# GNN kernel on one core: last pass turns sums back first, inverse deviations kept, placing picks ahead of the low copy

**Trace summary.** How to read it: one execution, slowest core, us unless ns; L and a number is a source line. 1 busy time by engine, 2 the same in 40 slices (tenths; PEclk the granted TensorE clock), 3 DMA queues, 4 the chain that set the end, 5 groups by cost and what they waited for, 6 DMA issues and landing times. The chain is left out here.

```text
span 3220.8 us, 66969 instructions
## 1 busy us (share of the span) xinstructions
PE 1841.5 (57%) x9618; PEld 1106.1 (34%) x9618; DVE 2484.1 (77%) x11593; ACT 2048.2 (64%) x4831; POOL 2209.6 (69%) x2285
## 2 busy tenths in 40 slices
PE   7996666479999996888888883333333332000000
PEld 6884444345555553444444441111111111000000
DVE  8996999999999995888989986455556666555554
ACT  7995877468888883888888873264546401444443
POOL 6777777067777775677777765676666665777776
PEclk9998999889999995778878875555555555555555
DMA  4310444167777774788878875666667633222221
GB/s 143 110 25 20 117 114 114 47 171 212 210 215 214 216 205 100 199 208 202 214 199 216 216 187 125 162 187 181 175 154 207 161 91 79 69 70 68 73 74 53
DMA packets 736782, 467.28 MB, mean 145 GB/s; under 512 B 411287, under 2 KB 622546, under 8 KB 736728
## 3 DMA queue, kind: packets, MB, share of 16 engines
q1 hardware_dynamic: 636084, 321.23, 36.8%
q0 software_dynamic: 75296, 92.22, 12.6%
q10 hardware_dynamic: 25348, 53.33, 5.4%
HBM read 271.38 MB, written 197.86 MB: 146 GB/s over the span
## 5 line engine op out<-in xcount | busy, mean ns | idle before, releaser
L1708 POOL DMA_INDIRECT rows_H<-tab,at_H x424 | 403.9, 952 | 214.6 <-DVE at_H L1761 110.4
L1009 POOL DMA_INDIRECT rec<-edge_x,pos x392 | 394.1, 1005 | 151.0 <-issue 133.0
L1211 POOL DMA_INDIRECT rows_M<-x_ext,at_M x400 | 378.2, 946 | 170.1 <-issue 101.9
L1983 POOL DMA_INDIRECT out_x<-res_L,to_L x384 | 373.7, 973 | 118.7 <-issue 105.1
L1729 ACT ACTIVATE node_H<-node_H,mean,M2n 125x64 f32<-125x64 f32 x800 | 273.6, 426 | 256.6 <-issue 150.5
L1869 PE MATMUL zT_H<-ident,z_H 128*64 128x128 f32 x496 | 150.5, 407 | 444.4 <-issue 351.4
L903 PE MATMUL gps<-table,hiT 125*128 125x400 bf16 x1568 | 307.2, 334 | 1.9 <-ACT table L950 1.1
L380 POOL DMA_INDIRECT edge_x<-in_x,x_at x196 | 204.4, 1043 | 70.2 <-issue 58.8
L563 POOL DMA_INDIRECT edge_x<-in_x,x_at x196 | 189.5, 967 | 67.6 <-issue 59.4
L2000 ACT ACTIVATE std_L<-M_L,coef 128x2 f32<-128x2 f32 x192 | 56.7, 295 | 275.9 <-DVE M_L L2062 275.9
L368 DVE TENSOR_SCALAR ohc<-iota,lo 128x400 bf16<-128x400 f16 x784 | 216.7, 318 | 0.0
(11 more groups left out here) (346 smaller groups left out, 6217.7 us busy)
## 6 DMA issues: line engine op xcount, KB each, us to landing
tab<-given_M SPq DMA_DIRECT2D x98, 384.0 KB
hibc_f<-dst_hi_rows SPq DMA_DIRECT2D x98, 256.0 KB
hibc<-hi_rows SPq DMA_DIRECT2D x98, 256.0 KB
srcbc<-src_rows SPq DMA_DIRECT2D x98, 256.0 KB
tab<-given_M SPq DMA_DIRECT2D x98, 256.0 KB
own<-given_M SPq DMA_DIRECT2D x98, 256.0 KB
own_L<-own SPq DMA_DIRECT2D x192, 128.0 KB
x_ext<-wide SPq DMA_DIRECT2D x100, 241.5 KB
```

Source lines behind the costliest of these rows:

```text
L1009: pool.indirect_dma_start(out=d.rec, out_offset=bass.IndirectOffsetOnAxis(ap=pos[:, s, j:j + 1], axis=0), in_=edge_x[:, i + s * (EB // 2), ...
L1211: pool.indirect_dma_start(out=rows[:, s, j, :], out_offset=None, in_=d.x_ext, in_offset=bass.IndirectOffsetOnAxis(ap=at[:, s, j:j + 1], ax ...
L1708: pool.indirect_dma_start(out=rows[:, s, j, :], out_offset=None, in_=gather, in_offset=bass.IndirectOffsetOnAxis(ap=at[:, s, j:j + 1], axi ...
L1983: pool.indirect_dma_start(out=d.out, out_offset=bass.IndirectOffsetOnAxis(ap=to[:, s, j:j + 1], axis=0), in_=res[:, s, j, :], in_offset=No ...
```

**Starting point.**

| | us |
|---|---|
| median of 3 runs | 3210.05 |
| profiled execution | 3222.55 |
| its span in the trace | 3220.8 |
| placing stage, first to last batch | 663 to 1212 |
| edge pass | 1225 to 1967 |
| last sum pass (H1) | 2402 to 2711 |
| results | 2711 to 3220 |

**Computes.**

```python
def _layernorm(x, axis=-1, eps=1e-05):
    m = jnp.mean(x, axis=axis, keepdims=True)
    v = jnp.var(x, axis=axis, keepdims=True)
    return (x - m) / jnp.sqrt(v + eps)

# layer 0: tgt = src_ids, src = dst_ids of the edge list
x_i, x_j = x[tgt], x[src]
h = relu(concatenate([x_i, x_j - x_i], axis=1) @ W + b)
out = maximum(segment_max(h, tgt, num_segments=N), 0.0)

# layer 1: row, col = edge list
deg = segment_sum(ones(E), col)
norm = deg_inv_sqrt[row] * deg_inv_sqrt[col]
stats = [x.mean(), x.std(ddof=1), N, E]
coeffs = softmax(W2 @ relu(W1 @ [x.mean(axis=0), stats] + b1) + b2)
result = coeffs[0] * x
for k in range(1, 6):
    tx = segment_sum(norm[:, None] * tx[col], row, num_segments=N)
    result = result + coeffs[k] * tx

x = _layernorm(x + layer0(x)); x = _layernorm(x + layer1(x))
```

**Change tried.** Three edits. In the placing stage ScalarE's `pick` of a batch comes before its `low` copy. In the edge pass the inverse deviations are written to a table `k.rstd` for all groups instead of a buffer of four slots, and the computation behind the loop uses them: the reciprocals there and the square root of the node variances are gone, ScalarE copies the kept inverses into `k.rn` instead, after a new semaphore `inverted` that VectorE gives when all inverses are written. In the last sum pass TensorE's list is `(1, turn_back), (0, turn)`. The other passes keep theirs.

```diff
-                    k.M2, k.total = (summed.enter_context(nc.sbuf_tensor(nm, [P, NG + 1, NST], FP32)) for nm in ("M2", "total"))
+                    k.M2, k.total, k.rstd = (
+                        summed.enter_context(nc.sbuf_tensor(nm, [P, NG + 1, NST], FP32)) for nm in ("M2", "total", "rstd_all"))
...
                         high(1 - s, i + s)
                         rows(i + s, 1 - s)
+                        pick(i, s)
                         low(1 - s, i + s)
-                        pick(i, s)
                         factor(i, s)
                 high(1, LAST)
                 rows(LAST, 1)
+                pick(LAST, 0)
                 low(1, LAST)
-                pick(LAST, 0)
                 factor(LAST, 0)
...
-        M2u = k.M2[:, 3:3 + LAST + 1, GT:2 * GT]
+        M2u, rstd_u = (kept[:, 3:3 + LAST + 1, GT:2 * GT] for kept in (k.M2, k.rstd))
+        rstd_c = k.rstd[0:NP, 0:NG, 2 * GT:]
...
+        def rstd(i, s, a=0, n=NST):
+            return k.rstd[:].rearrange("p g n -> p (g n)")[:, ds(i * (NS * NST) + (s * NST + a), n)]
...
-                    last = act.activation(row[:, s, j], u[:, s, j], ACT.Identity, scale=rstd[:, b, GT + j:GT + j + 1],
+                    last = act.activation(row[:, s, j], u[:, s, j], ACT.Identity, scale=rstd(n, b, GT + j, 1),
...
-            act.activation(chunks(k.dev), M2c, ACT.Sqrt, bias=k.eps[0:NP, :], scale=1.0 / C).then_inc(dev_done, 1)
+            act.wait_ge(inverted, 1)
+            act.activation(chunks(k.rn), rstd_c, ACT.Copy).then_inc(dev_done, 1)
...
-                dve.tensor_tensor(far_a[:, s], rstd[:, s, FAR_ST], weight, ALU.mult)
+                dve.tensor_tensor(far_a[:, s], rstd(i, s, 0, GT), weight, ALU.mult)
...
-                dve.reciprocal(rstd[:, s], std[:, s]).then_inc(small[s], 1)
+                last = dve.reciprocal(rstd(i, s), std[:, s])
+                last.then_inc(small[s], 1)
...
             all_squares(dve)
+            for s in range(NS):
+                dve.wait_ge(small[s], (NG // NS + (1 if s == 0 else 0)) * SMALL)
+            dve.sem_inc(inverted, 1)
             dve.wait_ge(told, NG)
             link(dve.memset(k.qs[:], 0.0))
             by_group = lambda kept: kept[:].rearrange("p (g n) -> p g n", n=GT)
-            link(dve.tensor_scalar(by_group(tu), M2u, 1.0 / C, EPS, ALU.mult, ALU.add))
-            link(dve.reciprocal(ru[:], tu[:]))
-            link(dve.tensor_tensor(by_group(ru), by_group(ru), M2u, ALU.mult))
+            link(dve.tensor_tensor(by_group(ru), M2u, rstd_u, ALU.mult))
+            link(dve.tensor_tensor(by_group(ru), by_group(ru), rstd_u, ALU.mult))
...
             dve.wait_ge(dev_done, 1)
-            link(dve.reciprocal(k.rn[:], k.dev[:]))
...
-            staggered(pe, rounds_more(pe), NS, (0, turn), (1, turn_back))
+            if final:
+                staggered(pe, rounds_more(pe), NS, (1, turn_back), (0, turn))
+            else:
+                staggered(pe, rounds_more(pe), NS, (0, turn), (1, turn_back))
```

More of the change, by code:

```diff
@@ L1092, in edge_pass @@
         st = sb("st", [P, NS, 2 * GT + KN, 6])
-        delta, both, std, rstd, shift = (sb(nm, [P, NS, NST]) for nm in ("delta", "both", "std", "rstd", "shift"))
+        delta, both, std, shift = (sb(nm, [P, NS, NST]) for nm in ("delta", "both", "std", "shift"))
         far_a, far_b = sb("far_a", [P, NS, GT]), sb("far_b", [P, NS, GT])
@@ L1118, in edge_pass @@
         zeroed, begun, told, d_blank = sem("zeroed_M"), sem("begun_M"), sem("told_M"), sem("d_blank_M")
-        dev_done, mch = sem("dev_done_M"), sem("mch_M")
+        dev_done, mch, inverted = sem("dev_done_M"), sem("mch_M"), sem("inverted_M")
         d_all, d_ready, d_in, d_kept = (sem(f"{nm}_M") for nm in ("d_all", "d_ready", "d_in", "d_kept"))
@@ L1468, in shifts @@
                 dve.wait_ge(small[s], i * SMALL + 5)
-                dve.scalar_tensor_tensor(shift[:, s], group(k.total, i, s), -0.5, rstd[:, s], ALU.mult, ALU.mult
+                dve.scalar_tensor_tensor(shift[:, s], group(k.total, i, s), -0.5, rstd(i, s), ALU.mult, ALU.mult
                                          ).then_inc(shift_done[s], 1)
@@ L1473, in shifts @@
                 dve.wait_ge(chunk_summed[s], i)
-                dve.tensor_tensor(idle_r[:, s], rstd[0:NP, s, CH_ST], k.idle[:, columns(i, s)], ALU.mult
+                dve.tensor_tensor(idle_r[:, s], rstd(i, s, 2 * GT, KN)[0:NP], k.idle[:, columns(i, s)], ALU.mult
                                   ).then_inc(idle_ready[s], 1)
```

**Estimate beforehand.** No engine bounds the whole kernel; VectorE and TensorE pace the last pass. Terms -35 + 1 + 2 + 3 + 0 = -29 from the median of 3210.05 gave about 3181 us, range 3160 to 3205.

**Outcome.** The edit saved 1.1% of the run time.

The changed kernel takes 3177.39 us, the median of 4 runs (3166.98 to 3181.67); the kernel before, run beside it, 3214.13 us (4 runs, 3201.03 to 3220.35). The ratio is 0.9886, with a 95% interval of 0.9845 to 0.9927. The forecast was 3181 us and faster. The profiled execution took 3181.67 us (span 3180.0), 40.8 us of span less than before, where the sum of the prediction had 29.

A forecast was written before the change was run, and what follows sets the result against it.

The forecast's parts named there:

- sum of the prediction: Whole kernel: -35 + 1 + 2 + 3 + 0 = -29 us; profiled execution about 3193.5, median about 3181.
- Part 1: Last pass, turn back ahead of turn on TensorE: GpSimd's 2.52 us a slot is next bound; -35 us together.
- Rival A: Last pass: GpSimd's floor is 2.69 us a slot, gain 19 not 32, time 3194; chance 0.20 with part of rival B.
- Rival D: Last pass: new order does nothing, the wait moves from `ahead` to the scan at full size; 3216 us; chance 0.04.
- Part 2: Edge pass, kept inverses: 7.5 us off VectorE's tail, hidden beside GpSimd's last gathers; +1 us there, +2 in the loop.
- ends of -1 and +3: End of the edge pass: the limits in us set around the +1 taken for GpSimd's gathers.
- The +1: End of the edge pass: one gather gains up to 0.75 us, four beside earlier multiplies lose up to 0.75 each; +1 us.
- The loop's +2: Edge pass loop: register operation of 57 ns before VectorE's reciprocal shows in 38 slots; 2.2, taken as +2 us.
- Part 3: Placing stage, picks ahead of low copy: VectorE's waits mostly go, worth 0; TensorE comes later, costing 3 us.
- rival B: Placing stage: the late low copy sets the pace, not absorbed in the high copy's wait; +47 us, 3225; in full, chance 0.05.
- the load as the pacer: Placing stage: factor, its store, next load, landing, factor again pace it; ScalarE waits 56.2 us in 67 batches.
- Rival C: Placing stage: VectorE sets the pace, so its waits are worth 35 us; time 3143; chance 0.07 with parts of it.

The follow-up runs named there:

- p1_only: Kernel before with only TensorE's list in the last pass changed, turn back ahead of turn; 3179.13 us, ratio 0.9902.
- one_after: Changed kernel with one gather a slot instead of two in the last pass, half of the rows left out; 3149.81 us, ratio 0.9759.
- the two tail kernels: Kernel before and changed kernel, each without GpSimd's small loop of the last three factor gathers; 3201.74 us (ratio 0.9984) and 3166.05 us (0.9877).
- tail_before: Kernel before without GpSimd's small loop of the last three factor gathers behind the edge pass; 3201.74 us, ratio 0.9984.
- p3_only: Kernel before with only the pick put ahead of the low copy in the placing stage; 3203.62 us, ratio 0.9997.
- one_before: Kernel before with one gather a slot instead of two in the last pass, half of the rows left out; 3209.71 us, ratio 0.9962.

**Why the prediction was right, and where not.**

**Part 1** was right in the mechanism and in size. The terms: gathers 262.5 instead of the 260.8 forecast, -30.7 for -32.4; behind the last gather -1.1 for -2.2 (-1.2 and -1). Sum -31.8 for -34.6. GpSimd's pace came out at 2.54 a slot, not 2.52; VectorE's index copy is still late now and then, 18.1 us in 57 gathers, which most likely makes the 0.02. Rival A had the floor at 2.69 and 19 us: the gathers deny it, the 0.47 at each slot's first gather was the distance of the copy. Rival D is denied by `p1_only`, where VectorE's scans wait 0.2 us in all for the rows' turn; in the slot of after shown above the turn comes 0.41 behind the turn back and the next scan 2.09 after the last. The loop's own pace of 2.17, hidden behind GpSimd in the full kernel, is shown by `one_after`.

**Part 2** was right that GpSimd hides VectorE's shorter tail: 7.2 us were saved on VectorE (7.5 forecast), and the stage's end came 2.1 us later in this pair, within the ends of -1 and +3. The +1 was a sum over gathers beside multiplies, and as such it came true: what the gathers take beyond 1.00 us adds up to 1.3 in before (1.20, 1.03, 1.36, 1.75) and 2.4 after (1.39, 1.45, 1.75, 1.75, 1.03). In the stage's length it can't be seen, since that moves by up to 6 us between profiles of one code. But the reason was weaker than the kernel's real margin. The prediction compared the ends of the two engines, 0.25 us apart, and so would have let VectorE decide if it were a third of a microsecond later. In fact (shown by the two tail kernels) the next block starts 1.80 behind VectorE and 6.63 behind GpSimd, and the margin was 5.1 us. The loop's +2 can't be seen: VectorE waits for the deviation 31 times, 16.8 us, against 38 and 16.9, the register operations ahead of its reciprocal take 40 and 46 ns instead of the 57 taken, and at equal clock the loops of both codes agree within 3 us.

**Part 3** was right in the direction of the waits, and its 3 us are neither shown nor denied. TensorE's new wait ahead of the look-ups is 51.9 us, 0.59 a batch. The prediction had 0.6 to 0.7 in a batch of two picks and 0.2 in one of one pick, 0.43 on average, so this term was too small by a quarter. The wait for the high copy fell by 37 us (both by TensorE's weight loads), about 0.7 of the new wait. So rival B, whose point was that less than a third would be absorbed, didn't come. The stage grew by 7.6 us in this pair, more than the 5 that the prediction allowed, and by 2.0 on average of five pairs that scatter from -2.7 to +7.6. Two sentences failed. VectorE's waits mostly go, it said; half of them stay, 15.6 of 32.0. And the load as the pacer holds only for 11 to 13 us in 542, so the stage is bound by several engines that are nearly level. Rival C needed VectorE to be the one of them that sets the pace. It is in the circle behind the load, but with 16 us of its waits gone the stage is no shorter.

**The sum.** The profiled execution came out at 3181.67 where the text had about 3193.5, 12 less. By terms it is 2.8 worse in part 1, 1.1 in the tail, 4.6 in the placing stage, some 3 better between the stages, and 18 better in the edge pass's loop. The step that failed is the one that made the sum against the profiled execution's own time and took the rest as unchanged: before's profile was taken at a granted clock of 0.80 in the edge pass, after's at 0.84, and the 16 us of that row go with it. Against the median the forecast is 4 us high (3181 for 3177.39); the ratio that it stood for, 3181/3210.05 = 0.9910, lies within the measured interval. That it is only 4 us is in part luck: the medians of the unchanged kernel in the four groups of runs lie 24 us apart (3205.32 to 3229.18), and the interval of the ratio is 26 us wide. What the experiments confirm is the term of part 1; those of parts 2 and 3 are smaller than what these runs can tell.

**What to carry to other kernels.**

Where two steps share an in-order queue, put the one whose input is ready first ahead, and read from a single slot's timeline what then comes last; the old loop's 2.87, the new loop's 2.17 and GpSimd's 2.54 (forecast 2.52) could all be read ahead of time, and the gain is the distance to the second bound, not the stall that goes (0.75 a slot gone, 0.33 gained). Shortening an engine's tail is worth nothing as long as another engine's end, with what its leaving the block costs, comes later. When a stage differs between two profiles and the change has no term of that size there, compare the granted clock of the stretch, and other profiles with the same code, before any explanation by the edit.

**What the hardware showed that was not expected.**

- Leaving a block costs by the engine that is last: the next block started 6.62 to 6.64 us behind GpSimd's last instruction in eleven profiles, also in the two where VectorE ended 3.2 us after GpSimd, and 1.80 us behind VectorE's in `tail_before`.
- The same loop was granted clocks from 0.80 to 0.88 in different executions of unchanged code, and took 697 to 665 us (664.6 at 0.87, 670.9 at 0.88).
- GpSimd's gathers of one row per partition have a median of 0.94 us in the last pass of before and take up to 1.75 us beside VectorE's multiplies of 125x800, at the end of the edge pass, before and after alike. In `p3_only` and `one_before` the last ones lie beside the reciprocal of 125x800 instead and take 0.99 to 1.03. The Trainium skill (GPSIMD Engine Reference, Specifications) has GpSimd contend with VectorE's instructions that have two SBUF inputs. The trace agrees for the wide ones. For the 128x128 ones of the last pass it does so at most in part: the median stays at 0.946 in the full kernel, but is 1.03 in `one_after` (0.94 in `one_before`), where the one gather of a slot runs beside both multiplies, the scan and the add. Whether these cause the 0.09, no run shows.
